# Router loaded once and replicated on TensorE, mixing matrices loaded by SyncE ahead of x, closing reordered, in an fp32 mixing-and-routing kernel

## The chip, the cores and the metric

One core of a Trainium2 chip. The metric is the device time of one execution in microseconds (us). Before and after are compared on the same chip; a profiled execution shows where the time goes.

## The reference, cut to what matters

x is (128, 64, 1024): 128 samples b, 64 channels, 1024 columns. A small network makes a 64x64 mixing matrix for each sample; the mixed rows go through a router over 64 experts, of which the 8 strongest are kept. All arithmetic is fp32.

```python
h = gelu(cond @ W0 + b0); h = gelu(h @ W1 + b1)
att = softmax(h @ W2 + b2)                              # (128, 8)
agg_w = einsum('bk,koi->boi', att, weight)              # (128, 64, 64)
agg_b = att @ bias_k                                    # (128, 64)
y = einsum('boi,bih->boh', agg_w, x) + agg_b[:, :, None]
flat = y.reshape(8192, 1024)
scores = softmax(flat @ router.T + router_bias)         # (8192, 64)
w, idx = top_k(scores, 8)
out = x + flat * w.sum() + scatter(w, idx) @ expert_bias
```

The kernel does not form y for the router: it computes x @ router.T first (z below) and mixes z with agg_w, which is the same sum in another order. The bias agg_b then adds agg_b times the sum of each router row (`r_sum`), and router_bias.

## The kernel before, in words

Two samples make one tile of 128 rows, so there are 64 tiles j (512 KB each) in 8 groups g of 8. For each group:

- VectorE turns the x tiles in 32x32 blocks into `xT_sb` (`turn`, L349), one half of the columns after the other. There is one buffer for each half, so a half of the next group waits until TensorE is done with this one.
- TensorE multiplies with `rT4` in 32-row strips (`make_half`, L473), 128 matmuls a half, into all four banks of `p_ps`. `rT4` is the router transposed in blocks and has the same contents on each strip of 32 partitions, four copies.
- ScalarE copies that (`keep_zp`, L237), TensorE transposes it (`make_z`, L483), ScalarE copies z (`keep_z`, L245), GpSimd adds z's two halves (L227), TensorE mixes it with the sample's matrix (`make_logits`, L498).
- VectorE adds the logit bias that GpSimd has made (L405), takes the softmax with ScalarE's exponentials (L256), the eight largest (L415, L422) and the weights that make the output: `shares` (L443), `w_sum`, `out_bias` and `aT_own` (L447).
- TensorE transposes the shares (`make_sT`, L489), ScalarE copies them (`keep_sT`, L252), and TensorE makes the output tiles, two at a time (`out_pair`, L523 to L529); ScalarE scales each into `out_sb` (`keep_out`, L264), and SyncE stores it. Output tiles before the last two groups have two homes in `out_ps`; those of the last two also use `p_ps`.

Every engine's program is written out by hand and runs in its order; all waits are on semaphores. SyncE's queue loads cond, W0, the router (L169), 16 tiles of x, the expert bias (two loads of 64 partitions), 10 more tiles of x (26 slots in all), and after that alternates: tile j+26 when output j is made, then the store of output j. ScalarE's queue loads the small rows and W1, W2; GpSimd's the mixing matrices (L200) and their bias (L201).

The router is read four times from memory, into all 128 partitions, in two parts of 32 experts:

```python
sp.dma_start(router_rep[part], router[Q * part:Q * part + Q, :].unsqueeze(0).to_broadcast([NQ, Q, H]))
```

VectorE transposes each part (`turn_router`, L360): the first in front of the softmax of the mixing network, the second inside it (L376 to L385). GpSimd then adds the columns of `rT4` in five steps (L211, L215) to the sums of the router's rows, which a matmul spreads over the partitions (L577).

The network's attention is transposed (L560), copied (L295) and spread by GpSimd over the eight slices of a matrix (`att_diag`, L207). With it TensorE makes the mixing matrices: of the first 16 tiles at once (early, L565, into `p_ps`, copied at L299), of the other 48 in eight slices (late, `make_late`, L541, copied at L273), of which four come before the first group and four inside it. The row terms (L574 to L577, copied at L305) carry the router's row sums, the router bias and agg_b.

In a group g from 2 on TensorE's order is: first half of g, third output pair of group g-2, second half of g, fourth pair of g-2, transposed shares of g-1, z of g, first pair of g-1, logits of g, second pair of g-1. In the last group (g = 7) the logits stand right behind z, ahead of the first pair of group 6; the third pair of group 6 comes behind that, then the shares of group 7 and all its pairs.

## Time and profile before

| | us |
|---|---|
| median of 3 runs | 258.19 (257.14 to 261.79) |
| the profiled execution | 257.23 |
| its span, first to last instruction | 255.4 |
| TensorE busy | 216.1 (85% of the span) |
| VectorE busy | 152.9 (60%) |
| ScalarE busy | 114.2 (45%) |
| GpSimd busy | 40.9 (16%) |

The profiled execution's time has 1.8 us outside the span. Engines in the profile: PE is TensorE's matmuls, PEld its weight loads, DVE VectorE, ACT ScalarE, POOL GpSimd, SP SyncE; SPq is SyncE's issuing of DMAs. Some matmuls leave two records: the 8 of L565 stand as x16. "Idle before" names what ended the wait.

### The profile page before, as it was taken

To read this page: it belongs to the slowest core of one execution; us is meant where nothing else is said; L and a number is where in the kernel's file an instruction comes from. 1 tells how busy PE (TensorE), PEld (TensorE's weight loads), DVE (VectorE), ACT (ScalarE), POOL (GpSimd) and SP (SyncE) were. 2 spreads that over 40 slices of the span, in tenths; PEclk is the share of its full clock that TensorE was granted. 3 is DMA by queue.
4 is the path that set the end of the run, shared out by engine and by line. 5 is a ranking of instruction groups with operands and counts; after the bars stand their busy time and mean duration, and the time that the engine had idled before them with its cause. 6 is when DMAs were issued, how large, how long until landed. Compare 5 with 4: busy or idle time off the path is not lost.

```text
span 255.4 us, 8018 instructions
## 1 busy us (share of the span) xinstructions
PE 216.1 (85%) x3508; PEld 120.2 (47%) x3508; DVE 152.9 (60%) x432; ACT 114.2 (45%) x124; POOL 40.9 (16%) x42
## 2 busy tenths in 40 slices
PE   3400498777999999999999999999999998699992
PEld 1300366467653545556555555555554554454330
DVE  3020794589989596929892889098839820391002
ACT  2200071323534377238533843384356437166772
POOL 5000472050230014001400140024003200100000
PEclk9999999999999999999999999999999999799998
DMA  5999999952098979999998999899975632248577
GB/s 98 222 207 212 401 346 368 325 206 85 22 316 301 330 262 369 376 339 312 351 404 284 325 373 343 280 345 364 371 259 223 242 153 96 86 166 325 226 298 303
DMA packets 19922, 69.69 MB, mean 273 GB/s; under 512 B 2398, under 2 KB 2784, under 8 KB 19888
## 3 DMA queue, kind: packets, MB, share of 16 engines
q1 hardware_dynamic: 19432, 68.82, 77.3%
q0 software_dynamic: 160, 0.30, 0.7%
q8 instruction: 27, 0.44, 0.7%
q10 hardware_dynamic: 296, 0.07, 0.1%
q14 instruction: 7, 0.06, 0.1%
HBM read 35.62 MB, written 33.55 MB: 271 GB/s over the span
## 4 chain that ended last, share of the span: by engine, by line
PE 66%; SPq 12%; issue 9%; DMA 7%; DVE 3%; POOL 1%; POOLq 1%; ACT 0%; DVEq 0%
PE out_ps L523 30%; PE p_ps L473 17%; SPq L164 11%; DMA x_sb<-in_x_dram 7%; PE out_ps L525 4%; PE p_ps L523 3%; PE p_ps L498 3%; PE p_ps L489 2%; PE p_ps L483 2%; DVE xT_sb L349 1%; PE out_ps L527 1%; PE p_ps L525 1%; DVE out_sb L457 1%; PE out_ps L529 1%; POOL logit_bias L224 1%
## 5 line engine op out<-in xcount | busy, mean ns | idle before, releaser
L523 PE MATMUL out_ps<-x_sb,aT_own 64*64 64x512 f32 x228 | 106.7, 600 | 0.1
L529 PE MATMUL out_ps<-x_sb,aT_own 64*64 64x512 f32 x228 | 106.8, 602 | 0.0
L527 PE MATMUL out_ps<-experts_sb,sT_sb 64*64 64x512 f32 x212 | 99.6, 604 | 0.4 <-issue 0.4
L525 PE MATMUL out_ps<-experts_sb,sT_sb 64*64 64x512 f32 x212 | 99.8, 604 | 0.0
L349 DVE STREAM_TRANSPOSE xT_sb<-x_sb 128x1024 f32<-128x1024 f32 x64 | 74.5, 1215 | 31.9 <-DMA x_sb<-in_x_dram 28.3
L264 ACT ACTIVATE out_sb<-out_ps,out_bias,w_sum 128x1024 f32<-128x1024 f32 (+1 forms) x57 | 65.9, 1191 | 51.4 <-PE out_ps L529 51.3
L473 PE MATMUL p_ps<-xT_sb,rT 32*64 32x256 f32 x2048 | 60.2, 378 | 2.4 <-issue 2.0
L473 PEld LDWEIGHTS p_ps<-xT_sb,rT 32*64 32x64 f32 x2048 | 47.1, 131 | 20.0 <-issue 14.2
L523 PEld LDWEIGHTS out_ps<-x_sb,aT_own 64*64 64x64 f32 x228 | 28.2, 134 | 50.0 <-issue 37.1
L227 POOL TENSOR_TENSOR z_halves<-z_halves 128x512 f32<-128x512 f32 x8 | 10.2, 1275 | 130.6 <-ACT z_halves L245 130.6
L529 PEld LDWEIGHTS out_ps<-x_sb,aT_own 64*64 64x64 f32 x228 | 28.2, 135 | 0.0
L525 PEld LDWEIGHTS out_ps<-experts_sb,sT_sb 64*64 64x64 f32 x212 | 26.0, 135 | 3.7 <-issue 3.7
L527 PEld LDWEIGHTS out_ps<-experts_sb,sT_sb 64*64 64x64 f32 x212 | 26.1, 135 | 2.1 <-issue 2.1
L237 ACT ACTIVATE zp_sb<-p_ps 128x1024 f32<-128x1024 f32 x8 | 8.2, 1024 | 25.1 <-PE p_ps L473 25.1
L405 DVE TENSOR_TENSOR scores<-p_ps,logit_bias 128x512 f32<-128x512 f32 x8 | 5.4, 677 | 18.5 <-PE p_ps L498 18.5
L256 ACT ACTIVATE scores<-scores 128x512 f32<-128x512 f32 x8 | 5.0, 630 | 23.3 <-DVE scores L410 23.3
L560 PE MATMUL out_ps<-ident,out_sb 128*128 128x128 f32 x1 | 0.5, 474 | 17.5 <-DVE out_sb L385 17.5
L360 DVE STREAM_TRANSPOSE rT<-out_sb 128x1024 f32<-128x1024 f32 x2 | 2.5, 1246 | 21.2 <-DMA out_sb<-L_ffn_router_weight_dram 21.2
L498 PE MATMUL p_ps<-z_halves,aT_all 64*64 64x64 f32 x256 | 9.4, 225 | 5.0 <-POOL z_halves L227 5.0
L529 PE MATMUL p_ps<-x_sb,aT_own 64*64 64x512 f32 x28 | 13.5, 592 | 0.0
L523 PE MATMUL p_ps<-x_sb,aT_own 64*64 64x512 f32 x28 | 13.5, 591 | 0.0
L498 PEld LDWEIGHTS p_ps<-z_halves,aT_all 64*64 64x64 f32 x256 | 9.1, 139 | 9.2 <-POOL z_halves L227 8.5
(102 smaller groups left out, 272.7 us busy)
## 6 DMA issues: line engine op xcount, KB each, us to landing
x_sb<-in_x_dram SPq DMA_DIRECT2D x64, 512.0 KB, 7.2
out_dram<-out_sb SPq DMA_DIRECT2D x62, 512.0 KB, 4.8
out_sb<-L_ffn_router_weight_dram SPq DMA_DIRECT2D x2, 512.0 KB
out_dram<-out_sb SPq DMA_DIRECT2D x4, 256.0 KB, 2.5
experts_sb<-n_L_ffn_expert_bias_dram SPq DMA_DIRECT2D x2, 256.0 KB, 12.0
out_sb<-in_L_cond_weight_dram POOLq DMA_DIRECT2D x2, 128.0 KB, 6.1
out_sb<-in_cond_dram SPq DMA_DIRECT2D x1, 64.0 KB, 1.8
out_sb<-in_L_cond_W_dram ACTq DMA_DIRECT2D x1, 64.0 KB
```

The source lines that it names most:

```text
L164: sp.dma_start(x_sb[:, j % SLOTS, :], x_tiles[j]).then_inc(x_loaded[j % SLOTS], 16)
L227: pool.tensor_tensor(z_sb, z_sb, z_halves[:, :, 1, :], ALU.add).then_inc(z_kept, 1)
L237: nc.scalar.activation(zp_sb[:].rearrange("p t (q r) -> p q t r", q=NQ), p_ps[:].rearrange("p (q n) -> p q n", q=NQ)[:, :, 0:Q * GT].rearr ...
L264: nc.scalar.activation(out_sb[:, j % OT, cols], out_bank(j)[:, cols], ACT.Identity, bias=out_bias[:, j % KEEP:j % KEEP + 1], scale=w_sum[: ...
L349: last = nc.vector.transpose(xT_sb[:, half, :, t:t + 2, :].rearrange("p c t r -> p t c r"), x_sb[:, j % SLOTS:j % SLOTS + 2, H // 2 * half ...
L405: nc.vector.tensor_tensor(scores[:, 0:n], logit_ps[:, 0:NE * n].rearrange("p (t e) -> p t e", t=n), logit_bias[:, 0:n], ALU.add).then_inc( ...
L473: last = nc.tensor.matmul(p_ps[NE * s:NE * s + NE, BANK * q:BANK * q + Q * GT], rT4[Q * q:Q * q + Q, HB // 2 * half + 2 * m + s, :], xT_sb ...
L498: last = nc.tensor.matmul(logit_ps[rows, NE * t:NE * t + NE], aT_all[rows, FIRST[g] + t, :], z_sb[rows, t, :], start=True, stop=True)
L523: nc.tensor.matmul(into[low, to_a], aT_own[low, own, :], x_sb[low, s, to_a], start=first, stop=last)
L525: nc.tensor.matmul(into[low, to_b], sT[high, own_high, low], experts_sb[high, to_b], start=first, stop=last)
L527: nc.tensor.matmul(into[high, to_a], sT[low, own_low, high], experts_sb[low, to_a], start=first, stop=last)
L529: done = nc.tensor.matmul(into[high, to_b], aT_own[high, own, :], x_sb[high, s, to_b], start=first, stop=last)
```

## The change

- The router is loaded once, 64 rows to 64 partitions. TensorE transposes it in eight blocks (`rT_sb`), and four matmuls of 512 columns with selection matrices (`select`, made by GpSimd from the identity) write its four copies into `p_ps`; ScalarE copies them to `rT4` in two steps. VectorE no longer turns the router.
- The sums of the router's rows come from one VectorE reduction (`r_total`), spread by one matmul. GpSimd's five additions are gone.
- The mixing matrices and their bias are loaded by SyncE, behind the router and ahead of x; b0 is loaded ahead of W1.
- The early matrices, row terms and late slices use other banks, so that `p_ps` is free for the router copies; late slices 1 and 2 wait for the early copies, slice 3 for the copy of the row terms, and the row terms move behind slice 0.
- In the last group both halves come first, then the third pair of group 5, the shares of group 6, z, the fourth pair of group 5, the logits, and the first three pairs of group 6. ScalarE's order follows, and the transposed shares of group 6 have a buffer of their own.

```diff
-        router_rep = [out_sb[:, 1, :], out_sb[:, 2, :]]
+        router_sb = out_sb[0:NE, 1, :]
+        rT_sb = out_sb[:, 2, 0:HC * NE].rearrange("p (c e) -> p c e", c=HC)
+        select = out_sb[:, 2, HC * NE:].rearrange("p (b q r) -> p b q r", b=NQ, q=NQ)
@@ SyncE
-            for part in range(2):
-                sp.dma_start(router_rep[part], router[Q * part:Q * part + Q, :].unsqueeze(0).to_broadcast([NQ, Q, H])).then_inc(router_loaded[part], 16)
+            sp.dma_start(router_sb, router).then_inc(router_loaded, 16)
+            for p in range(PAIR):
+                rows = slice(C * p, C * p + C)
+                sp.dma_start(w_rows[rows, :, p, :], w_koi.rearrange("k (s g) i -> (k s) g i", g=GS)).then_inc(mats_loaded, 16)
+                sp.dma_start(bias_rows[rows, p, :],
+                               bias_k.unsqueeze(1).to_broadcast([K, OS, C])).then_inc(mats_loaded, 16)
             for j in range(2 * GT):
                 load_x(j)
@@ GpSimd
-            for p in range(PAIR):
-                rows = slice(C * p, C * p + C)
-                pool.dma_start(w_rows[rows, :, p, :], w_koi.rearrange("k (s g) i -> (k s) g i", g=GS)).then_inc(mats_loaded, 16)
...
-            pool.wait_ge(rT4_ready, 2)
-            pool.tensor_tensor(r_part, rT4[0:Q, 0:width, :], rT4[0:Q, width:HB, :], ALU.add).then_inc(r_part_added, 1)
...
+            pool.wait_ge(consts_set, 3)
+            pool.tensor_copy(select, ident[:].rearrange("p (b r) -> p b r", r=Q).unsqueeze(2).to_broadcast([P, NQ, NQ, Q])).then_inc(select_set, 1)
@@ ScalarE
+            def keep_rT4(half):
+                act.wait_ge(rT4_done, half + 1)
+                nc.scalar.activation(rT4[:].rearrange("p (c b) e -> p b c e", b=NQ)[:, 2 * half:2 * half + 2],
+                                     p_ps[:, 2 * BANK * half:2 * BANK * (half + 1)].rearrange("p (b c e) -> p b c e", b=2, c=HC),
+                                     ACT.Copy).then_inc(rT4_kept, 1)
...
             nc.scalar.activation(act_warm[:], ones[:, 0:1], ACT.Exp)
+            act.wait_ge(rT_done, 1)
+            nc.scalar.activation(rT_sb, p_ps[:, 0:BANK].rearrange("p (c e) -> p c e", c=HC), ACT.Copy).then_inc(rT_kept, 1)
             act.wait_ge(net_dve, 3)
             nc.scalar.activation(att_exp[:], att_shifted[:], ACT.Exp).then_inc(net_act, 1)
+            keep_rT4(0)
             act.wait_ge(net_pe, 5)
...
+            keep_rT4(1)
@@ ScalarE, the last group
+            keep_zp(NG - 1)
+            keep_pair(NG - 3, 2)
+            keep_z(NG - 1)
+            keep_sT(NG - 2, 0)
+            keep_sT(NG - 2, 1)
+            keep_pair(NG - 3, 3)
+            exponentials(NG - 1)
+            keep_pair(NG - 2, 0)
+            keep_pair(NG - 2, 1)
             keep_pair(NG - 2, 2)
@@ VectorE
-            turn_router(0)
+            dve.wait_ge(router_loaded, 16)
+            nc.vector.tensor_reduce(r_total[:], router_sb, AX.X, ALU.add).then_inc(r_total_ready, 1)
             dve.wait_ge(net_pe, 4)
...
-            turn_router(1)
@@ TensorE
+            def make_rT4(half):
+                for b in (2 * half, 2 * half + 1):
+                    last = nc.tensor.matmul(p_ps[:, BANK * b:BANK * (b + 1)], select[:, b].rearrange("p q r -> p (q r)"),
+                                            rT_sb.rearrange("p c e -> p (c e)"), start=True, stop=True)
+                last.then_inc(rT4_done, 1)
+
             def make_late(s):
+                if s in (1, 2):
+                    pe.wait_ge(early_kept, s)
+                if s == 3:
+                    pe.wait_ge(small_kept, 1)
...
             nc.tensor.matmul(h2_ps, w1_sb, h1T_sb, start=False, stop=True).then_inc(net_pe, 1)
+            pe.wait_ge(router_loaded, 16)
+            for c in range(HC):
+                last = nc.tensor.transpose(p_ps[:, NE * c:NE * c + NE], router_sb[:, P * c:P * c + P], ident[0:NE, 0:NE])
+            last.then_inc(rT_done, 1)
             pe.wait_ge(net_loaded[2], 32)
...
             nc.tensor.matmul(att_ps, h2T_sb, w2_sb[:], start=False, stop=True).then_inc(net_pe, 1)
+            pe.wait_ge(rT_kept, 1)
+            pe.wait_ge(select_set, 1)
+            make_rT4(0)
             pe.wait_ge(net_dve, 6)
             nc.tensor.transpose(attT_ps, wide, ident[:]).then_inc(net_pe, 1)
+            make_rT4(1)
...
+            pe.wait_ge(r_total_ready, 1)
+            nc.tensor.matmul(terms_ps[:, 0:NE], r_total[:].to_broadcast([NE, P]), ident[0:NE, 0:NE], start=True, stop=True).then_inc(small_done, 1)
+            for s in range(1, 4):
+                make_late(s)
+            pe.wait_ge(rT4_kept, 2)
             make_half(0, 0)
@@ TensorE, the last group
+            make_half(NG - 1, 0)
+            make_half(NG - 1, 1)
+            out_pair(NG - 3, 2)
+            pe.wait_ge(zp_kept, NG)
+            make_sT(NG - 2)
+            make_z(NG - 1)
+            out_pair(NG - 3, 3)
+            make_logits(NG - 1)
+            out_pair(NG - 2, 0)
+            out_pair(NG - 2, 1)
             out_pair(NG - 2, 2)
             pe.wait_ge(out_kept, TAIL + 4)
             make_sT(NG - 1)
```

## Rows read from the trace of the kernel before

**Rows 1.** The page, part 2: GB/s moved in 40 equal slices of the span.
```profile
GB/s 98 222 207 212 401 346 368 325 206 85 22 316 301 330 262 369 376 339 312 351 404 284 325 373 343 280 345 364 371 259 223 242 153 96 86 166 325 226 298 303
```

**Rows 2.** Windows: stretch, its length, busy us of each engine, PEclk, DMA share, GB/s.
```profile
1.00:3.00 2.00, 0.31 (x1) 0.18 (x1) 1.64 (x5) 0.00 (x0) 1.71 (x4) 1.00 0.37 96
6.00:16.00 10.00, 2.63 (x8) 2.00 (x8) 0.00 (x0) 1.76 (x3) 0.00 (x0) 1.00 1.02 211
...
26.00:36.00 10.00, 6.71 (x23) 4.98 (x23) 8.76 (x10) 3.53 (x6) 6.27 (x7) 1.00 1.03 410
36.00:40.00 4.00, 4.00 (x74) 2.77 (x80) 2.46 (x3) 2.61 (x4) 2.32 (x2) 1.00 1.03 250
...
66.00:199.00 133.00, 132.06 (x2253) 69.91 (x2256) 100.76 (x270) 67.40 (x69) 22.83 (x18) 1.00 0.89 318
```

**Rows 3.** The chain that ended last, 0 to 56 us: start, duration, what.
```profile
6.56 6.47 SPq L164
...
31.24 17.48 DMA x_sb<-in_x_dram
```

**Rows 4.** Timeline of VectorE, head: start, duration, instruction, idle before and its releaser.
```profile
16.16 1.25 DVE L360 STREAM_TRANSPOSE rT<-out_sb 128x1024 f32<-128x1024 f32 x1 [12.70 <-DMA out_sb<-L_ffn_router_weight_dram]
...
26.23 1.25 DVE L360 STREAM_TRANSPOSE rT<-out_sb 128x1024 f32<-128x1024 f32 x1 [8.51 <-DMA out_sb<-L_ffn_router_weight_dram]
...
28.61 2.37 DVE L349 STREAM_TRANSPOSE xT_sb<-x_sb 128x1024 f32<-128x1024 f32 x2 [0.57 <-DMA x_sb<-in_x_dram]
...
54.49 0.65 DVE L405 TENSOR_TENSOR scores<-p_ps,logit_bias 128x512 f32<-128x512 f32 x1
```

**Rows 5.** Timeline of TensorE, head (same columns).
```profile
9.49 0.59 PE L556 MATMUL out_ps<-scores,ones 1*128 1x8 f32 x2 [0.81 <-DMA scores<-in_L_cond_b_dram]
...
29.76 3.76 PE L565 MATMUL p_ps<-sT_sb,out_sb 128*128 128x128 f32 x16 [1.20 <-POOL sT_sb L207]
33.31 2.56 PE L541 MATMUL out_ps<-sT_sb,out_sb 128*128 128x384 f32 x4
...
36.88 1.56 PE L541 MATMUL out_ps<-sT_sb,out_sb 128*128 128x384 f32 x4
38.37 5.17 PE L473 MATMUL p_ps<-xT_sb,rT 32*64 32x256 f32 x177
45.19 2.41 PE L473 MATMUL p_ps<-xT_sb,rT 32*64 32x256 f32 x79 [1.64 <-issue]
...
55.29 5.01 PE L473 MATMUL p_ps<-xT_sb,rT 32*64 32x256 f32 x176 [0.32 <-DVE scores L405]
```

**Rows 6.** Timeline of ScalarE, head (same columns).
```profile
10.31 0.20 ACT L289 ACTIVATE act_warm<-ones 128x1 f32<-128x1 f32 x1
...
31.85 1.09 ACT L299 ACTIVATE aT_all<-p_ps 128x512 f32<-128x512 f32 x1 [2.79 <-PE p_ps L565]
...
47.70 1.02 ACT L237 ACTIVATE zp_sb<-p_ps 128x1024 f32<-128x1024 f32 x1 [8.32 <-PE p_ps L473]
```

**Rows 7.** DMA issues: tensor, queue, count, size of one, median us to landing.
```profile
out_sb<-in_cond_dram SPq DMA_DIRECT2D x1, 64.0 KB, 1.8
```

**Rows 8.** Closing: window at the lower clock; then timeline rows of TensorE, GpSimd and VectorE.
```profile
219.30:222.20 2.90, 2.90 (x42) 1.98 (x46) 1.20 (x2) 0.00 (x0) 0.00 (x0) 0.59 0.02 6
...
199.66 3.71 PE L473 MATMUL p_ps<-xT_sb,rT 32*64 32x256 f32 x128
...
206.89 3.71 PE L473 MATMUL p_ps<-xT_sb,rT 32*64 32x256 f32 x128
...
217.99 1.26 POOL L227 TENSOR_TENSOR z_halves<-z_halves 128x512 f32<-128x512 f32 x1 [18.27 <-ACT z_halves L245]
...
219.30 1.43 PE L498 MATMUL p_ps<-z_halves,aT_all 64*64 64x64 f32 x29 [3.21 <-POOL z_halves L227]
...
228.83 0.20 DVE L443 COPY shares<-shares 128x64 f32<-128x64 f32 x1
...
232.34 1.09 PE L489 MATMUL p_ps<-ident,shares 128*128 128x128 f32 x8
```

More of the change, by code:

```diff
@@ L24 @@
 HB = H // Q
+HC = H // P
 BANK = 512
@@ L78, in adaln_ffn_kernel @@
         ident_pair = sb("ident_pair", [P, C])
+        r_total = sb("r_total", [NE, 1])
         ones = sb("ones", [P, P])
@@ L104, in adaln_ffn_kernel @@
         h2_ps, att_ps = out_ps[1][:, 0:B], out_ps[1][:, BANK:BANK + K]
-        attT_ps, terms_ps = out_ps[0][:, 0:B], p_ps[:, 2 * BANK:2 * BANK + 2 * NE + NJ]
-        early_ps = p_ps[:, 0:2 * BANK]
-        late_ps = [out_ps[s // HH][:, BANK * (s % HH):BANK * (s % HH + 1)] for s in range(2 * HH)]
+        attT_ps, terms_ps = out_ps[0][:, 0:B], out_ps[0][:, BANK:BANK + 2 * NE + NJ]
+        late_ps = [out_ps[0][:, 0:BANK], out_ps[1][:, 0:BANK], out_ps[1][:, BANK:2 * BANK], out_ps[0][:, BANK:2 * BANK]]
         cond_loaded = sem("cond_loaded")
@@ L111, in adaln_ffn_kernel @@
         mats_loaded = sem("mats_loaded")
[L112 removed]
+        router_loaded, rb_loaded = sem("router_loaded"), sem("rb_loaded")
         experts_loaded = sem("experts_loaded")
@@ L120, in adaln_ffn_kernel @@
         attT_kept, early_diag, late_diag = sem("attT_kept"), sem("early_diag"), sem("late_diag")
-        rT4_ready, r_part_added = sem("rT4_ready"), sem("r_part_added")
+        rT_done, rT_kept = sem("rT_done"), sem("rT_kept")
+        rT4_done, rT4_kept = sem("rT4_done"), sem("rT4_kept")
+        select_set, r_total_ready = sem("select_set"), sem("r_total_ready")
         small_done, small_kept = sem("small_done"), sem("small_kept")
@@ L153, in sT_of @@
         def sT_of(g):
-            return sT_last if g == NG - 1 else sT_sb[:]
+            return sT_closing[:, g - NG + 2] if g >= NG - 2 else sT_sb[:]
         def sT_bank(g):
@@ L197, in _ @@
             pool.memset(ones[:], 1.0).then_inc(consts_set, 1)
-            for p in range(PAIR):
-                rows = slice(C * p, C * p + C)
-                pool.dma_start(w_rows[rows, :, p, :], w_koi.rearrange("k (s g) i -> (k s) g i", g=GS)).then_inc(mats_loaded, 16)
-                pool.dma_start(bias_rows[rows, p, :],
-                               bias_k.unsqueeze(1).to_broadcast([K, OS, C])).then_inc(mats_loaded, 16)
+            pool.wait_ge(consts_set, 3)
+            pool.tensor_copy(select, ident[:].rearrange("p (b r) -> p b r", r=Q).unsqueeze(2).to_broadcast([P, NQ, NQ, Q])).then_inc(select_set, 1)
             pool.wait_ge(dve_consts, 1)
@@ L208, in _ @@
                                    own_slice[:].unsqueeze(2).to_broadcast([P, OS, n]), ALU.mult).then_inc(diag_set, 1)
-            width = HB // 2
-            pool.wait_ge(rT4_ready, 2)
-            pool.tensor_tensor(r_part, rT4[0:Q, 0:width, :], rT4[0:Q, width:HB, :], ALU.add).then_inc(r_part_added, 1)
-            for n in range(1, R_STEPS):
-                width //= 2
-                pool.wait_ge(r_part_added, n)
-                pool.tensor_tensor(r_part[:, 0:width], r_part[:, 0:width], r_part[:, width:2 * width], ALU.add).then_inc(r_part_added, 1)
             pool.wait_ge(small_kept, 1)
@@ L248, in keep_sT @@
                 act.wait_ge(sT_done, 2 * g + part + 1)
-                if 1 <= g < NG - 1:
+                if 1 <= g < NG - 2:
                     act.wait_ge(out_done, FIRST[g])
@@ L314, in _ @@
             keep_late(7)
-            for g in range(1, NG):
+            for g in range(1, NG - 1):
                 if g >= 2:
@@ L356, in turn @@
                     turn_pair(g, half, pair)
-            def turn_router(part):
-                dve.wait_ge(router_loaded[part], 16)
-                nc.vector.transpose(rT4[:, :, Q * part:Q * part + Q], router_rep[part].rearrange("p (c r) -> p c r", r=Q)).then_inc(rT4_ready, 1)
             for p in range(PAIR):
@@ L564, in _ @@
             for s in range(GS):
-                last = nc.tensor.matmul(early_ps[:, P * s:P * s + P], w_rows[:, s, :, :].rearrange("p a i -> p (a i)"),
+                last = nc.tensor.matmul(out_ps[1][:, P * s:P * s + P], w_rows[:, s, :, :].rearrange("p a i -> p (a i)"),
                                         att_diag[:, :, 0:EARLY], start=True, stop=True)
@@ L575, in _ @@
             nc.tensor.matmul(terms_ps[:, 2 * NE:], rows_b, att_diag[:, 0, :], start=True, stop=True)
-            pe.wait_ge(r_part_added, R_STEPS)
-            nc.tensor.matmul(terms_ps[:, 0:NE], ones[0:Q, :], r_part[:, 0, :], start=True, stop=True).then_inc(small_done, 1)
-            make_late(2)
-            make_late(3)
-            pe.wait_ge(rT4_ready, 2)
-            pe.wait_ge(early_kept, HH)
-            pe.wait_ge(small_kept, 1)
+            pe.wait_ge(r_total_ready, 1)
+            nc.tensor.matmul(terms_ps[:, 0:NE], r_total[:].to_broadcast([NE, P]), ident[0:NE, 0:NE], start=True, stop=True).then_inc(small_done, 1)
+            for s in range(1, 4):
+                make_late(s)
+            pe.wait_ge(rT4_kept, 2)
             make_half(0, 0)
@@ L590, in _ @@
             make_late(7)
-            for g in range(1, NG):
+            for g in range(1, NG - 1):
                 make_half(g, 0)
```

24 lines of the change are left out of this document (6 added, 18 removed).

## The prediction

> **What bounds the kernel now.** I read the page's slices first: the GB/s row shows some 210 GB/s in the second to fourth slice, 400 after that, and little around slices 10 and 11 [rows 1]. Then the windows, to see which engine each stretch belongs to [rows 2]: from 66 to 199 us TensorE is busy 132.06 of 133 us, so only work taken from TensorE would gain there; from 6 to 16 us it is busy 2.63 of 10, while the DMA engines are booked full at 211 GB/s, and from 26 us on the same engines move 410 GB/s.
>
> The chain that ended last says what the head waits for [rows 3]: it runs through SyncE's issue queue (one x issue was held for 6.47 us) and then through an x landing at 48.7 us. VectorE's timeline says why [rows 4]: it is in order, and its first router transpose starts at 16.16 us, the second at 26.23. The softmax of the mixing network sits between and behind them, and the first x tiles are there only at 28.61. The two router parts are 512 KB each and land 10.1 us apart, which is 52 GB/s, an eighth of 410. That is four of sixteen engines at half rate, and the router's access pattern has an outermost size of 4 (four copies). My reading is that the router sits on a few engines, and that every x tile, spread over all engines, is complete only when its share behind the router has landed on those few. The Trainium skill, page "DMA: Bandwidth & Descriptors", section "Why a DMA increments its semaphore by 16 and not by 1", has this as a rule: the engine count is the largest number up to 16 that divides the slowest dimensions of both sides. By it the old router ran on 4 engines and the new one (64 rows) runs on 16; the old bias load by SyncE would take 8. The arithmetic of the rows agrees.
>
> In the closing the timeline shows TensorE idle for 3.21 us in front of the last group's logits, waiting for GpSimd's addition at 217.99, and the granted clock down to 0.59 in the 2.9 us after it (the level below full speed is 1.2 GHz) [rows 8].
>
> **The change, part by part.** All times are of the profiled execution: span 255.4 us, time 257.23, which is 0.96 below the median of 258.19. Gains are taken from 257.23.
>
> *Loads.* 1 MB of router becomes 256 KB. It goes to 64 partitions, as the expert bias does, whose stretch ran at 250 GB/s [rows 2]: 1.0 us. The matrices move from GpSimd's queue to SyncE's, ahead of x: two loads of 128 KB and two of 16 KB, in pieces of 256 B (64 x 8 and 64 a side, 1152 in all, 72 an engine). No row shows such pieces. The nearest is cond, 128 pieces of 512 B, landed in 1.8 us [rows 7]. Below, the bytes alone at 410 GB/s are 0.7 us; above, if all of cond's 1.8 us were its 8 pieces an engine, 72 would take 16 us. I take 2.5 us, from 1:3 us, where pieces of 512 B moved with the engines 37% busy at 96 GB/s [rows 2], thus 260 GB/s when busy, and half that for half the size. The page's section "Why small descriptors are slow" would give a 256 B piece 11 cycles instead of 8; by that the matrices take about 1.0 us, and the sum does not change. SyncE issues four more loads first (about 0.5 us each, the slope of its other issues), so x begins at some 6 us and, at 410 GB/s, lands a tile every 1.28 us: x7 near 17, x15 near 27, against 28.61 for x1 now. The x issues queued behind have this cover: nothing reads x before VectorE is through the softmax (13 us below).
>
> *Network.* Two router transposes (1.25 us each) and, more, their waits leave VectorE; a reduction of 1024 columns (about 1.2 us) comes in, under the waits for b1. The attention logits end at about 10.6 now (the bias row starts at 9.49, after 0.81 of waiting for b2, and a partner of its size, 0.59, follows) [rows 5]. Eight transposes go in front: eight took 1.09 us at full speed (L489) [rows 8], double at half speed, less 0.8 us in which TensorE waits for b2 anyway: 12.0. Softmax adds about 1.3 (an estimate from the short VectorE steps behind 26.23). b1 and b2 are single rows that came late, and with the pile gone they may come earlier: worth 0 to 2.9, I take 1.0 at the end.
>
> *Replication.* Four matmuls of 512 columns. Two of 384 columns (four records) took 2.56 us at 33.31 and 1.56 at 36.88 [rows 5], so TensorE ran at half speed for about 6 us after its idleness though the granted clock reads 1.00. For two of 512 that makes 3.4 or 2.1 us. ScalarE has its copy of the transposed router ready at about 11.4 (warm-up done at 10.5, then most of a 1.02 us copy for half its columns) [rows 6]. Then: first pair 12.0 to 15.4; transposed attention, queued behind it, to 15.9; second pair to 18.6. ScalarE copies the first pair (1.02) ahead of the attention: 16.9; GpSimd's product, an estimated 0.6 (half of its 1.26 us addition, for a quarter of the columns), to 17.5. Its selection copy, 0.5 to 1.6 us early on, hides under the network. Eight early products took 3.76 us at half speed [rows 5], 2.2 now with TensorE dense since 12: 20.8. Last early copy, 512 columns, 1.09 [rows 6]: 21.9; one late copy and the row terms, 384 and 192 columns, by the same rate 1.2: 23.1; the fourth late product, which newly waits for the row terms, 0.78: 23.9. VectorE's transposes (13.3 plus seven of 1.2) are done before that, so the first half starts at 23.9 instead of 38.37: **14.5 us**. All at full speed with an early b2 gives 20.5, all at half speed 26.5. GpSimd's tree of router sums, which stood in front of the row terms, is gone with it; the reduction that replaces it is long done.
>
> *To the second group.* From 38.37 to 55.29 are 16.9 us [rows 5], with VectorE's scores (54.49) last because x15 was late. TensorE's own chain is two halves 7.3, copy 1.02, transposes 1.1, copy 1.02, addition 1.3, logits 1.2 (1.43 at the lower clock [rows 8]), late products 1.6, gaps 0.7: 15.2. The 1.64 us issue stall in front of the second part of the first halves may return; I count half of it: 16.0, **0.9 us** gained. Behind that each instruction has the same order up to the last group, and the x ring stands earlier relative to the work, not later: 0.
>
> *Closing.* The second half moves ahead of one output pair; that pair covers the copy of zp, and the next one covers the copy (1.02) and addition (1.26) of z. A half and a pair are 7.23 us between the two L473 rows [rows 8], so a pair is 3.6. From logits to the last L489 are 13.04 us; at full speed 1.0 plus three pairs, 11.8: 1.2 lost to the clock. Gain 3.21 + 1.2 = **4.4 us**. The shares, ready 9.5 us after the logits start at present (228.83), still precede the three pairs' end. What may be late next is the output copies: two pairs now follow with only the logits between, on two banks, so up to 0.8 us of stall; the closing is worth 0 to 4.6.
>
> Sum: 14.5 + 1.0 + 0.9 + 4.4 = 20.8; 257.2 - 20.8 = **236.4 us**.
>
> **The rivals.**
> *A, x stays slow.* If the 211 GB/s were not the router's doing, x would keep 2.5 us a tile: x15 near 46, scores 5.8 us behind it as now (54.49 after 48.7), the second group at 52.6. Gain 2.7 + 4.4: 250.1 us. For it: x was halved on all engines, not on four. Against: the rate doubles just when the second part lands.
> *B, the short pieces hold x back (slower).* x queues behind 72 pieces on each engine. With p us a piece, x15 lands at 4 + 72p + 20.5, scores 5.8 later. The head loses more than the closing's 4.4 when that exceeds 58.9, so from p = 0.40 on; at 0.5 the scores come at 66.3, 11.8 late: 264.6 us. Against: cond allows at most 0.22 a piece, latency included. The page's rule on pieces under 512 B points this way but not this far.
> *C, the closing gives nothing*, the copies of ScalarE holding the banks: 240.8 us. For it: ScalarE is in order and gets five copies in a row; against: each is 1.2 us to a pair's 3.6 for two.
> *D, the TensorE path is the new bound*, at half speed throughout and with the b rows as late as now: 26.5 to the first half, 16.9 to the second group: 241 us.
>
> **How the numbers follow.** Forecast 0.70, A 0.08, B 0.03, C 0.09, D 0.10. The forecast's own range is 232 to 240, from 20.5 to 26 for the first half and 3.6 to 4.6 in the closing. The range 231 to 243 takes in C and D, with a little more on both sides for the early b rows and for C and D together, and leaves out A and B. About 2% is what a measurement of this kernel tells from no change. Faster: all but B and a third of A, 0.94; same 0.035; slower 0.025.
>
> **What would show it.** Right: 400 GB/s from some 6 us on; no VectorE wait on the router past 8 us; first L473 between 21 and 26 us and the second group's near 40; x waits gone from VectorE before 30 us; no idle over 1 us in front of the last group's logits and a granted clock of 1.00 there. Wrong: x landing 2.5 us apart (A) or not before 30 us (B), TensorE idle between output pairs of the closing (C), matmuls of 512 columns at 1.7 us each all through (D).

## The result, and the profile after

The changed kernel takes 239.37 us (median of 4 runs, 237.58 to 240.71) beside 259.11 for the kernel before in the same session: a ratio of 0.926 [0.915, 0.936], 7.4% faster. The forecast was 236.4 with a range of 231 to 243. The profiled execution took 240.71 us, with a span of 238.8 against 255.4. Some executions, of either kernel, are disturbed, a few us longer at a lower clock: ratios leave them out, medians and ranges don't, and three of the four runs of experiment 1 (which therefore has no ratio) and the profiles of experiments 1 and 4 are of such executions.

The page of the kernel after, granted clock and GB/s in 40 slices of 5.97 us, and the instruction queue:

```profile
span 238.8 us, 8045 instructions
...
PEclk9999999979979999999999999999999999999999
...
GB/s 126 373 418 408 334 393 407 51 3 240 402 139 282 303 368 397 321 290 371 399 283 294 357 402 327 311 343 377 340 196 207 267 43 176 178 282 250 310 290 282
...
q8 instruction: 28, 0.46, 0.8%
```

Where [rows 1] had 222, 207 and 212 in slices two to four, here are 373, 418 and 408. The windows (columns as in [rows 2]) say the same, and show two stretches in which the clock is halved:

```profile
6.00:16.00 10.00, 9.72 (x31) 5.51 (x31) 7.21 (x11) 4.40 (x9) 1.19 (x2) 1.00 1.01 391
...
37.28:58.72 21.44, 19.37 (x377) 12.20 (x379) 19.79 (x55) 8.60 (x11) 6.29 (x5) 0.92 0.45 155
58.72:87.38 28.66, 26.82 (x440) 13.63 (x443) 18.34 (x53) 12.76 (x14) 3.94 (x4) 0.94 0.82 289
47.90:51.30 3.40, 3.40 (x18) 2.12 (x20) 3.40 (x4) 1.92 (x3) 0.29 (x1) 0.50 0.02 5
65.00:68.40 3.40, 3.40 (x20) 1.05 (x16) 3.12 (x4) 0.00 (x0) 0.00 (x0) 0.50 0.50 201
```

In the first, 6 to 16 us, TensorE is busy 9.72 of 10 us, where it was 2.63 [rows 2]. The chain that ended last has no SyncE issue and no x landing in it any more [rows 3]; it starts with a bias row, goes on through ScalarE's second table load (L292), and holds issue stalls of TensorE (idle time for which the profile shows no cause):

```profile
2.15 3.32 DMA scores<-in_L_cond_b_dram
...
7.37 1.28 ACT L292
...
25.85 1.29 issue
...
44.41 0.56 issue
...
62.34 1.83 issue
```

TensorE's timeline, head (L548 is the replication, L591 the early products, L481 the halves):

```profile
8.53 0.59 PE L580 MATMUL out_ps<-w_sb,out_sb 128*128 128x8 f32 x2
9.40 3.78 PE L548 MATMUL p_ps<-out_sb 128*128 128x512 f32 x4 [0.28 <-ACT out_sb L294]
12.97 0.42 PE L585 MATMUL out_ps<-ident,out_sb 128*128 128x128 f32 x1
13.19 2.17 PE L548 MATMUL p_ps<-out_sb 128*128 128x512 f32 x4
15.29 2.02 PE L591 MATMUL out_ps<-sT_sb,out_sb 128*128 128x128 f32 x16
...
21.11 4.74 PE L481 MATMUL p_ps<-xT_sb,rT 32*64 32x256 f32 x161
27.14 2.85 PE L481 MATMUL p_ps<-xT_sb,rT 32*64 32x256 f32 x95 [1.29 <-issue]
...
37.28 7.13 PE L481 MATMUL p_ps<-xT_sb,rT 32*64 32x256 f32 x240
44.97 0.69 PE L481 MATMUL p_ps<-xT_sb,rT 32*64 32x256 f32 x16 [0.56 <-issue]
47.03 1.13 PE L497 MATMUL out_ps<-ident,shares 128*128 128x128 f32 x8 [1.37 <-ACT zp_sb L234]
```

The first half starts at 21.11 instead of 38.37, the second group (group 1) at 37.28 instead of 55.29 [rows 5]. VectorE's timeline, against [rows 4], has one reduction under the b1 wait. The x turns of group 0 run without a wait on x to speak of; in group 1 VectorE waits 2.16 us for x14 and x15, until 30.59. TensorE doesn't feel that: the scores (L413) end at 36.92, and group 1 follows at 37.28 without idle time:

```profile
5.54 1.21 DVE L383 TENSOR_REDUCE r_total<-out_sb 64x1 f32<-64x1024 f32 x1 [1.97 <-DMA out_sb<-L_ffn_router_weight_dram]
...
10.46 6.93 DVE L361 STREAM_TRANSPOSE xT_sb<-x_sb 128x1024 f32<-128x1024 f32 x6
17.57 2.37 DVE L361 STREAM_TRANSPOSE xT_sb<-x_sb 128x1024 f32<-128x1024 f32 x2 [0.18 <-DMA x_sb<-in_x_dram]
...
30.59 5.75 DVE L361 STREAM_TRANSPOSE xT_sb<-x_sb 128x1024 f32<-128x1024 f32 x5 [2.16 <-DMA x_sb<-in_x_dram]
36.26 0.66 DVE L413 TENSOR_TENSOR scores<-p_ps,logit_bias 128x512 f32<-128x512 f32 x1
```

In the closing, GpSimd's addition and VectorE's first step behind the logits, and the window of the last group, answer to [rows 8]. No row of TensorE has an idle time over 0.2 us in that window, and the clock stays at 1.00:

```profile
201.68 1.28 POOL L224 TENSOR_TENSOR z_halves<-z_halves 128x512 f32<-128x512 f32 x1 [14.10 <-ACT z_halves L242]
```
```profile
205.18 0.69 DVE L413 TENSOR_TENSOR scores<-p_ps,logit_bias 128x512 f32<-128x512 f32 x1 [11.25 <-PE p_ps L506]
```
```profile
187.58:215.55 27.97, 27.97 (x466) 15.11 (x466) 15.13 (x85) 15.29 (x16) 1.28 (x1) 1.00 0.46 183
```

The balance, by the starts of the groups' first halves. Up to group 1: 55.29 - 37.28 = 18.0 us gained. From there to the last group's first half: 199.66 - 55.29 = 144.4 before and 187.58 - 37.28 = 150.3 after, 5.9 lost. From that half to the last group's transposed shares: 232.34 - 199.66 = 32.7 before, 28.0 after, 4.7 gained. Behind that 0.2 is lost. Together 18.0 - 5.9 + 4.7 - 0.2 = 16.6, the difference of the spans.

The 5.9 us is the open question of this result: groups 1 and 2 took 21.44 and 28.66 us, where they took 18.94 (55.29 to 74.23) and 26.27 (74.23 to 100.50) before. That is 4.9 us. Two half-clock stretches of 3.4 us cost 1.7 each, and the stalls are 0.56 and 1.83: together 5.8, which is more than the loss, because before was not clean there either (TensorE stalled 0.41 us ahead of 80.15 in group 2, and waited 0.33 us longer for zp). Another 1.6 is in group 6 (26.04 against 24.43), where a stall of 0.48 stands; the three groups between came out 0.6 shorter (74.16 against 74.73). The wait for zp at 45.66 (1.37) is no loss: before had 1.70 at that place.

### The profile page after: what moved, and what is told of

It is laid out like the page before. It is cut to its first block, busy times and chain, and to the rows that moved or that the text cites. A ratio compares the mean times of both kernels' runs of the same rounds, so it can differ in the third digit from the quotient of the medians.

```text
span 238.8 us, 8045 instructions
## 1 busy us (share of the span) xinstructions
PE 222.2 (93%) x3524; PEld 120.0 (50%) x3524; DVE 151.3 (63%) x431; ACT 116.2 (49%) x127; POOL 33.8 (14%) x34
## 4 chain that ended last, share of the span: by engine, by line
PE 90%; ACT 2%; issue 2%; DMA 1%; DVE 1%; ACTq 1%; POOL 1%; DVEq 0%
PE out_ps L531 39%; PE p_ps L481 25%; PE p_ps L531 5%; PE p_ps L491 3%; PE p_ps L506 3%; PE p_ps L497 3%; PE out_ps L533 2%; PE p_ps L548 2%; PE out_ps L559 2%; DMA scores<-in_L_cond_b_dram 1%; PE out_ps L535 1%; PE out_ps L537 1%; ACT zp_sb L234 1%; PE out_ps L591 1%; DVE out_sb L465 1%
## 5 line engine op out<-in xcount | busy, mean ns | idle before, releaser
L531 PE MATMUL out_ps<-x_sb,aT_own 64*64 64x512 f32 x228 | 108.2, 606 | 0.0
L537 PE MATMUL out_ps<-x_sb,aT_own 64*64 64x512 f32 x228 | 108.1, 606 | 0.0
L535 PE MATMUL out_ps<-experts_sb,sT_sb 64*64 64x512 f32 x192 | 91.5, 611 | 0.5 <-issue 0.5
L533 PE MATMUL out_ps<-experts_sb,sT_sb 64*64 64x512 f32 x192 | 91.7, 612 | 0.0
L481 PE MATMUL p_ps<-xT_sb,rT 32*64 32x256 f32 x2048 | 60.5, 377 | 3.8 <-issue 3.7
L481 PEld LDWEIGHTS p_ps<-xT_sb,rT 32*64 32x64 f32 x2048 | 46.8, 131 | 21.7 <-issue 15.6
L535 PEld LDWEIGHTS out_ps<-experts_sb,sT_sb 64*64 64x64 f32 x192 | 23.6, 135 | 0.1
L533 PEld LDWEIGHTS out_ps<-experts_sb,sT_sb 64*64 64x64 f32 x192 | 23.4, 135 | 0.4 <-issue 0.3
L535 PE MATMUL out_ps<-experts_sb,xT_sb 64*64 64x512 f32 x36 | 17.3, 592 | 0.0
L533 PE MATMUL out_ps<-experts_sb,xT_sb 64*64 64x512 f32 x36 | 17.3, 592 | 0.0
L413 DVE TENSOR_TENSOR scores<-p_ps,logit_bias 128x512 f32<-128x512 f32 x8 | 5.4, 677 | 13.9 <-PE p_ps L506 13.7
L535 PE MATMUL p_ps<-experts_sb,xT_sb 64*64 64x512 f32 x28 | 13.5, 591 | 0.0
L533 PE MATMUL p_ps<-experts_sb,xT_sb 64*64 64x512 f32 x28 | 13.5, 591 | 0.0
## 6 DMA issues: line engine op xcount, KB each, us to landing
experts_sb<-n_L_ffn_expert_bias_dram SPq DMA_DIRECT2D x2, 256.0 KB, 16.6
```

What stands on the lines that cost most here:

```text
L481: last = nc.tensor.matmul(p_ps[NE * s:NE * s + NE, BANK * q:BANK * q + Q * GT], rT4[Q * q:Q * q + Q, HB // 2 * half + 2 * m + s, :], xT_sb ...
L531: nc.tensor.matmul(into[low, to_a], aT_own[low, own, :], x_sb[low, s, to_a], start=first, stop=last)
L533: nc.tensor.matmul(into[low, to_b], sT[high, own_high, low], experts_sb[high, to_b], start=first, stop=last)
L535: nc.tensor.matmul(into[high, to_a], sT[low, own_low, high], experts_sb[low, to_a], start=first, stop=last)
L537: done = nc.tensor.matmul(into[high, to_b], aT_own[high, own, :], x_sb[high, s, to_b], start=first, stop=last)
```

## The experiments

**1. Was it the few engines?** The kernel before, with nothing changed but that each router part is issued as four loads of 32 rows:

```diff
-                sp.dma_start(router_rep[part], router[Q * part:Q * part + Q, :].unsqueeze(0).to_broadcast([NQ, Q, H])).then_inc(router_loaded[part], 16)
+                for q in range(NQ):
+                    sp.dma_start(router_rep[part][Q * q:Q * q + Q, :], router[Q * part:Q * part + Q, :]).then_inc(router_loaded[part], 16)
...
```

VectorE waits for all four loads of a part.

> The kernel before with one edit: each of the two router loads is issued as four loads of 32 rows to 32 partitions, the same 1 MB in all, the same VectorE transposes, the same closing. Theory (the old loads sat on a few DMA engines because of their outermost size of 4, and every x tile waited for those few): the stretch 6 to 16 us moves well over 300 GB/s, the second router transpose starts before 11 us instead of 26.23, the first L473 starts near 23 us instead of 38.37, and the time falls by 11 to 17 us, to 242 to 248. So most of the change's gain needs neither the single load nor TensorE's replication. Rival (reading the router four times is what costs, on whatever engines): 200 GB/s until the router has landed, the first L473 after 33 us, less than 5 us gained.

Measured: 245.74 us (median of 4, 240.81 to 247.78), beside 258.01 for before. VectorE, then TensorE, then the page's GB/s:

```profile
7.45 1.25 DVE L361 STREAM_TRANSPOSE rT<-out_sb 128x1024 f32<-128x1024 f32 x1 [3.97 <-DMA out_sb<-L_ffn_router_weight_dram]
10.36 1.25 DVE L361 STREAM_TRANSPOSE rT<-out_sb 128x1024 f32<-128x1024 f32 x1 [1.35 <-DMA out_sb<-L_ffn_router_weight_dram]
```
```profile
22.50 5.17 PE L474 MATMUL p_ps<-xT_sb,rT 32*64 32x256 f32 x177
```
```profile
GB/s 154 310 409 409 387 331 409 183 0 116 318 325 287 325 379 377 308 306 377 381 309 312 362 372 288 308 365 399 337 222 180 175 175 172 4 226 296 269 294 298
```

The same megabyte of router, in other pieces, is turned at 7.45 and 10.36 instead of 16.16 and 26.23, x moves at up to 409 GB/s, and the first half starts at 22.50. The megabyte was not the trouble; the form of the two loads was. That this form sits on four engines is worked out and not seen, since the trace doesn't name a transfer's engine. A part is 128 pieces of 4 KB, 32 on each of four engines. By the trace's record of transfers the median piece of before took 0.31 us from 6 to 26 us, so 32 in a row make 9.9 us, and the parts come 10.1 us apart [rows 4]. On 16 engines they would make 2.5. But four in five of all pieces of that stretch took over 0.25 us, and most of them are x's (in after the median is 0.16 us from 8 to 16 us), so "four engines" is not the whole of it: why pieces elsewhere took twice as long too, no run here shows. The rule of the Trainium skill (page "DMA: Bandwidth & Descriptors", section "Why a DMA increments its semaphore by 16 and not by 1"), by which 32 rows to 32 partitions use 16 engines and an outermost size of four uses 4, agrees with this run; what such a load does to the transfers behind it is the runs' own: 207 to 222 GB/s for everything [rows 1], against 409.

In this profile group 1 starts at 40.38, 14.9 us earlier than in before, and the middle gives 2.8 of that back: 147.2 us from there to the last group against 144.4, with a stall of 1.99 us in group 1 and a lower clock behind it. The quickest of the four runs, 240.81, is 17 us under before's median.

**2. The same with the closing of after**, so that of the change only the single load, the replication on TensorE and the places of the matrices and of b0 are missing (of the closing, TensorE's part stands here; ScalarE's order and the buffer of the shares follow as in the change):

```diff
+            make_half(NG - 1, 0)
+            make_half(NG - 1, 1)
+            out_pair(NG - 3, 2)
...
+            make_z(NG - 1)
+            out_pair(NG - 3, 3)
+            make_logits(NG - 1)
```

> The kernel of e1_router_spread with the closing of the kernel after, so all of the change but the single load, the replication on TensorE, GpSimd's matrix loads moved and b0 moved. Theory: 4 to 5 us under e1_router_spread, 238 to 244, level with the kernel after within 3 us; if TensorE's replication is worth something by itself, the kernel after is over 3 us faster than this one. Rival (the closing gives nothing by itself): equal to e1_router_spread.

Measured: 238.21 us (237.44 to 239.48), ratio 0.926 [0.920, 0.932], level with after (239.37, ratio 0.926). TensorE:

```profile
21.73 5.14 PE L480 MATMUL p_ps<-xT_sb,rT 32*64 32x256 f32 x177 [0.41 <-DVE xT_sb L356]
...
40.31 5.40 PE L480 MATMUL p_ps<-xT_sb,rT 32*64 32x256 f32 x128 [2.06 <-DVE scores L412]
```

So by the total the gain is to be had with eight plain loads instead of two replicating ones; the single load and the replication on TensorE buy nothing that shows in it. In the trace group 1 does start 3.0 us later than in after (40.31 against 37.28), and the middle gives it back (145.7 us to the last group against 150.3). TensorE waits 2.06 us for VectorE there. That is not for the router turns as such: VectorE stood idle behind them, waiting for x14 and x15, which came at 33.52 where after has 30.59:

```profile
33.52 5.75 DVE L356 STREAM_TRANSPOSE xT_sb<-x_sb 128x1024 f32<-128x1024 f32 x5 [3.19 <-DMA x_sb<-in_x_dram]
```

For the closing, 4 to 5 us were expected between experiments 1 and 2. It is 7.5 by the medians, 2.6 from experiment 1's quickest run, and 5.1 in the traces from the last group's first half to the end (55.7 and 50.7).

**3. The queue of the matrices.** After, with the four loads back on GpSimd's queue:

```diff
@@ SyncE
-                sp.dma_start(w_rows[rows, :, p, :], w_koi.rearrange("k (s g) i -> (k s) g i", g=GS)).then_inc(mats_loaded, 16)
...
@@ GpSimd
+                pool.dma_start(w_rows[rows, :, p, :], w_koi.rearrange("k (s g) i -> (k s) g i", g=GS)).then_inc(mats_loaded, 16)
...
```

> The kernel after with the matrices and their bias issued from GpSimd's queue again, in front of the selection copy, and x issued right behind the router. Theory: nothing reads the matrices before about 15 us and they land by 9, x is 2 us earlier and not needed; so within 1% of the kernel after (239.4), the first L473 at 21 to 22 us. Rival (the queue matters): the matrices land after 15 us behind x, the early products L591 wait for them, and the time is over 2 us longer.

Measured: 238.51 us (237.19 to 239.32), ratio 0.926 [0.920, 0.933]; the first half starts at 21.11, to the hundredth where after has it. The move to SyncE's queue is worth nothing.

**4. The closing.** After, with the last two groups in the order of before (ScalarE's part and the buffer follow it):

```diff
-            for g in range(1, NG - 1):
+            for g in range(1, NG):
...
-            make_half(NG - 1, 0)
-            make_half(NG - 1, 1)
-            out_pair(NG - 3, 2)
...
```

> The kernel after with the closing of the kernel before (order of TensorE and ScalarE, buffer of the shares of group 6). Theory: from the last group's first L481 to its transposed shares 32.7 us instead of 28.0, a pause of 3.2 us before the last logits and the lower clock behind it; 4.4 to 5.1 us slower than e10_after_again. Rival (the closing hides behind the stores anyway): less than 2 us slower.

Measured: 241.25 us (239.85 to 248.31), ratio 0.932 [0.924, 0.939]; after, on the same chip, 238.44 (experiment 5). The pause is back to the hundredth [rows 8]:

```profile
210.12 1.28 PE L500 MATMUL p_ps<-z_halves,aT_all 64*64 64x64 f32 x29 [3.21 <-POOL z_halves L224]
```

From the last group's first half to the end of the span this profile needs 56.0 us (190.47 to 246.5), before 55.7 and after 51.2: 4.8 us for the closing by the traces. By the medians it is 2.8, and the two ratios differ by 0.011 while their intervals reach 0.007 and 0.008 to each side and overlap: the pause and its half clock are shown, their price in the medians is not settled.

**5. After once more**, for the loss in the middle:

> The kernel after, unchanged, so that the next three are measured beside it on one chip. Both theories: 237 to 241 us, ratio 0.92 to 0.93, first L481 at 21 us, a stall of TensorE at the same places of the program (behind 112 and behind 240 of the 256 matmuls of group 1's halves), of other lengths.

Measured: 238.44 us (236.06 to 239.65), ratio 0.921 [0.913, 0.929]. The profiled execution took 236.06. TensorE in group 1, and the window from group 1 to the last group:

```profile
38.05 3.28 PE L481 MATMUL p_ps<-xT_sb,rT 32*64 32x256 f32 x112
41.51 4.42 PE L481 MATMUL p_ps<-xT_sb,rT 32*64 32x256 f32 x144 [0.19 <-issue]
47.31 1.06 PE L497 MATMUL out_ps<-ident,shares 128*128 128x128 f32 x8 [1.37 <-ACT zp_sb L234]
```
```profile
38.05:182.92 144.87, 141.42 (x2529) 77.97 (x2528) 110.42 (x315) 72.23 (x76) 25.62 (x20) 1.00 0.86 305
```

Same kernel, no half clock, and the middle takes 144.9 us, as before (144.4). The loss comes and goes with the execution; the medians of 239.4 and 238.4 beside this execution's 236.06 say that most carry some of it. The 1.37 us pause for zp is there too, so that pause alone doesn't bring the clock down.

**6. Filling the pause.** After, with three idle matmuls of 256 columns (nothing reads their result) ahead of the wait for zp in group 1 (the two theories: the pause at 45.66 lowers the clock, or the stalls do):

```diff
+                if g == 1:
+                    for n in range(3):
+                        nc.tensor.matmul(out_ps[0][:, 0:BANK // 2], ident[:], x_sb[:, FIRST[1], 0:BANK // 2], start=True, stop=True)
```

> The kernel after with three idle matmuls of 256 columns (128 partitions, the result is not read) in front of group 1's wait for the copy of zp, where TensorE is idle for 1.37 us at 45.66 and its clock is at 0.5 from 47.90 to 51.31. Theory (the two pauses of 0.56 and 1.37 us close together brought the clock down): no row of half clock near 48 to 51 us, the fourth transposes L491 and the first outputs at full speed, about 1.7 us gained. Rival (the clock falls for another reason, or falls later): the half clock is still there or has moved, less than 0.7 us gained.

Measured: 235.70 us (235.14 to 238.00), ratio 0.918 [0.910, 0.925]. TensorE, then the stretch at the lower clock:

```profile
43.73 5.83 PE L481 MATMUL p_ps<-xT_sb,rT 32*64 32x256 f32 x144 [2.77 <-issue]
49.49 1.56 PE L627 MATMUL out_ps<-x_sb,ident 128*128 128x256 f32 x6
```
```profile
44.47:47.88 3.41, 3.41 (x79) 3.41 (x71) 3.41 (x13) 0.00 (x0) 0.00 (x0) 0.50 0.05 19
```

The filler is in place, no pause follows it, and yet the clock was halved, before the filler, behind a stall of 2.77 us. So a stall, where it is long, is enough; in after the first half-clock stretch stood behind a stall and the pause together (0.56 and 1.37; in experiment 3 it was 1.39 and 1.37), the second behind a stall of 1.83. The median is 2.7 us below experiment 5's, which was run on another chip; by the ratios it is 0.8, and the intervals overlap. The profiled execution is the slowest of the four. The other three took 235.1 to 235.9 at a mean granted clock of 0.996 to 1.000 (here 0.992), so the clock fell less in them or not at all. Whether the filler did that is not shown: the executions of after range from 0.986 to 0.999.

**7. What the stalls are.** They stand behind 112 and 240 of group 1's 256 matmuls (128 apart, 256 instructions with the weight loads) and behind 125 of group 2's. The page's instruction queues hold 0.46 + 0.06 MB for 8045 instructions, 65 bytes each, so a 16.4 KB packet (0.46 MB in 28) is about 256 instructions: the theory was that TensorE waits for its own code, late behind x on the same DMA engines. After, with x16 to x25 held back until group 1's halves are done:

```diff
+            sp.wait_ge(zp_done, 2)
             for j in range(2 * GT, SLOTS):
                 load_x(j)
```

> The kernel after; SyncE waits for the end of group 1's two halves before it issues x tiles 16 to 25, so no x load is under way while TensorE runs these halves (37 to 45 us). Theory (TensorE's stalls inside the halves are its next instructions arriving late behind x loads on the DMA engines): the stalls behind 112 and 240 matmuls of group 1 together are under 0.4 us, against 0.7 to 2.8 in the three kernels seen, and the half clock near 45 to 51 us is gone or comes from the wait for zp alone; 0 to 2 us gained if VectorE's transposes of group 2 do not become late. Rival (the stalls are TensorE's own, whatever the loads): they stay at 0.5 us or more.

Measured: 245.82 us (243.18 to 247.95), ratio 0.949 [0.941, 0.957]: slower than after, where 0 to 2 us of gain were expected. TensorE:

```profile
38.03 7.16 PE L482 MATMUL p_ps<-xT_sb,rT 32*64 32x256 f32 x256
...
66.59 6.61 PE L482 MATMUL p_ps<-xT_sb,rT 32*64 32x256 f32 x128 [9.95 <-DVE scores L414]
```

The mechanism is borne out: without x loads, group 1's 256 matmuls are one row without a stall, here and in experiment 8. The price was wrong: x16 to x23 come too late for group 2, which waits 9.95 us, and then the clock is at 0.50 from 58.9 to 72.5. The packets fit it, by the trace's record of transfers: here the one for these matmuls ran from 36.55 to 37.43, ahead of them (the only packet on any queue in that microsecond), and nothing stalled. In after, one ran from 24.76 to 25.79 among 132 packets of data, and the stall ended at 27.14; in experiment 6, 41.18 to 42.21 and 43.73; in group 2 of after, 61.99 to 62.95 and 64.18; in group 6, 170.19 to 172.58 (2.4 us for one packet) and 173.90. Each stall ends 1.2 to 1.5 us after such a packet.

**8. Both**, held x and filler:

```diff
+            sp.wait_ge(zp_done, 2)
...
+                if g == 1:
+                    for n in range(3):
...
```

> e5_hold_x with the three idle matmuls of e4_filler_in_group_1. Theory (two causes, late instructions and the wait for zp, each enough to bring the clock down): no half clock between 14 us and the end and 2 to 4 us under e10_after_again. Rival (one of them is enough to undo the loss): no better than e4_filler_in_group_1, 235.7.

Measured: 246.29 us (245.06 to 248.23), ratio 0.955 [0.948, 0.962]. Group 1 has no stall and no pause, and group 2 waits 9.47 us for x: as experiment 7, a miss for the same reason.

**9. The gap without the late x.** x16 to x23 are issued ahead of the experts' bias, and only x24 and x25 wait for group 1's halves:

```diff
-            for j in range(2 * GT):
+            for j in range(3 * GT):
                 load_x(j)
...
-            for j in range(2 * GT, SLOTS):
+            sp.wait_ge(zp_done, 2)
+            for j in range(3 * GT, SLOTS):
```

> The kernel after with SyncE's early loads in another order: x tiles 0 to 23, then the expert bias, then tiles 24 and 25 only when group 1's halves are done. VectorE's transposes of group 2 have their tiles before 38 us, so nothing becomes late as it did in e5_hold_x; the loads are over at about 40 us. Theory (late instructions behind x loads): the stalls of group 1's halves, 0.2 to 2.8 us in the kernels seen, are under 0.5 us together and the half clock that starts between 43 and 48 us in five of seven profiles is gone; 1 to 3 us under e10_after_again (238.4), 235 to 237.5. Rival (the stalls come by chance and the order does not matter): 238 to 239.5.

Measured: 236.75 us (234.93 to 240.19), ratio 0.916 [0.911, 0.920]. The profile (234.93) has no half clock in the middle and no stall in group 2, and one of 0.96 us behind 112 matmuls of group 1, where under 0.5 was expected. The time is 1.7 us under experiment 5's by the medians, on another chip, and 1.3 by the ratios, whose intervals overlap: a gain is likely and not settled.

**10. That order with the filler:**

```diff
+            sp.wait_ge(zp_done, 2)
+            for j in range(3 * GT, SLOTS):
...
+                if g == 1:
+                    for n in range(3):
+                        nc.tensor.matmul(out_ps[0][:, 0:BANK // 2], ident[:], x_sb[:, FIRST[1], 0:BANK // 2], start=True, stop=True)
```

> e11_x_before_experts with the three idle matmuls of e4_filler_in_group_1 in front of group 1's wait for zp. They also move TensorE's later instructions by twelve places, after which e4 had no stall in the first half of group 2 (1.3 to 2.1 us in the others). Theory: 0 to 3 us under e11, 233.5 to 236.5, no half clock after 14 us. Rival (the filler does nothing once group 1 has no stall): equal to e11.

Measured: 236.70 us (234.65 to 239.25), ratio 0.912 [0.908, 0.917]. TensorE:

```profile
42.66 4.15 PE L482 MATMUL p_ps<-xT_sb,rT 32*64 32x256 f32 x144 [1.51 <-issue]
46.74 1.56 PE L628 MATMUL out_ps<-x_sb,ident 128*128 128x256 f32 x6
```

A stall of 1.51 us and no half clock. While TensorE stood still the DMA engines were nearly idle:

```profile
41.15:42.66 1.51, 0.00 (x1) 0.00 (x0) 1.48 (x15) 0.00 (x0) 0.00 (x0) 1.00 0.02 8
```

So a stall doesn't need x loads beside it. Its packet ran from 39.96 to 41.18, when the loads were thinning out (73 GB/s), and the stall ended 1.5 us behind it; that the loads ahead had kept the packet waiting is a reading that fits, not shown. This is the fastest kernel by ratio, 8.8% under before, where after is at 7.4 and 7.9%, but its interval overlaps both of after's a little; against experiment 9 it is the same within the intervals, so the filler adds nothing that shows.

**11. VectorE's turns under that order:** experiment 2 with the order and the filler of 10 (against before, beside the closing):

```diff
+                for q in range(NQ):
+                    sp.dma_start(router_rep[part][Q * q:Q * q + Q, :], router[Q * part:Q * part + Q, :]).then_inc(router_loaded[part], 16)
-            for j in range(2 * GT):
+            for j in range(3 * GT):
...
+                if g == 1:
+                    for n in range(3):
...
```

> e7_spread_and_closing (VectorE turns the router, four loads a part over all engines, GpSimd's matrix loads) with the order of loads and the filler of e12_order_and_filler. Theory (the replication on TensorE is worth nothing in time): within 2 us of e12. Rival (VectorE's two router turns, 2.5 us, delay group 0's scores, 2.06 us of TensorE idle before group 1 in e7): 2 to 4 us slower than e12.

Measured: 239.29 us (238.34 to 240.24), ratio 0.928 [0.925, 0.932], 2.6 us slower than 10. Here the single load and the replication on TensorE together are worth something: this profile has a stall of 2.77 us at 42.0 and half clock from 44.3 to 47.7, about 1.3 + 1.7 us more than 10's, and with the first half at 21.48 and group 1 at 38.29 (10: 21.41 and 37.88) the head itself differs by 0.4. The wait of experiment 2 in front of group 1 is gone: with the new order x14 and x15 came at 31.82. Five of the six executions have a mean granted clock of 0.988 to 0.993, and five of the six of experiment 10 have 0.995 to 0.999, so the lower clock is the rule here and not an accident of one execution; why the stall in front of it is longer stays open.

## Why the prediction was right, and where a size was off

*The few engines:* that the replicating loads held x back was right, and is shown by experiment 1. The count of four rests on the arithmetic there, and the half rate, which the prediction took into its 52 GB/s without a reason, has none yet. Rival A (x stays slow) falls: x0 to x5 are turned from 10.46 without a wait.

*Loads:* right in the total. The short pieces held nothing back; the bound of 16 us at the upper end was far off, and rival B fell. x7 came at 17.6 (17 was forecast), but x15 only near 30.6 instead of 27, so one sign of being right (no x wait of VectorE behind 30 us) was narrowly missed, at no cost to TensorE. The move of the matrices, which the sum left at nothing beyond that, is worth nothing (experiment 3).

*Network and replication:* 23.9 for the first half, 22.9 with the early b rows; it was 21.1. The path from the replication's first matmul to the first half was priced well, 12.0 to 23.9 by the forecast and 9.40 to 21.11 in the trace, 11.9 and 11.7. The step that was mis-sized is what stands ahead of it: the attention logits end at 9.1, not 10.6 (the b1 wait is 0.78 us; the 1.0 for early b rows was its expected part), and the eight transposes, priced at the way from 10.6 to 12.0, ran from 6.97 ahead of the logits and off the path. What the first pair waited for was ScalarE: its second table load (1.28 us from 7.37) stands ahead of its copy of the transposed router; moving that load was not tried. Within the path the first pair took 3.78 us where 3.4 was set, the second 2.17 at the other level. Rival D (half speed throughout) fell.

*To the second group:* 0.9 predicted; 16.92 before, 16.17 after, 0.75. The returning issue stall was counted at half of 1.64 and is 1.29.

*Closing:* 4.4 predicted, 4.7 in the trace (27.97 against 32.68), 4.8 against the old closing in the same head. The pause and the half clock behind it are gone as described, and the copies of ScalarE don't hold the next pair, so rival C falls. By medians it is 2.8 (experiment 4), which isn't reconciled with the traces.

*The middle:* counted at 0, "the x ring stands earlier relative to the work". This term failed: it cost 5.9 us in the profiled execution and 0.5 in another of the same kernel (experiment 5). The ring is earlier, but full-rate x loads now run while the halves of groups 1 and 2 are being fetched, and code arrives late behind them, sometimes long enough for the clock to fall. For group 1 this is shown by holding the loads back (experiments 7 and 8); for groups 2 and 6 it rests on the packets alone. In the kernel before, group 1's halves began at 55.29 and ran 7.24 us as one piece, with DMA down to 85 GB/s (slice ten of [rows 1]). The forecast had the stall of this kind in its rows (1.64 us at 45.19 [rows 5]), priced it once in the first group, and didn't ask where else the faster loads would meet it. Two terms were under-counted, the head by 1.6 and the closing by 0.3 us, and this one took 5.9: from 236.4 that is 240.4, and 240.71 was measured. That the median of 239.37 still lies in the range is in part luck: the range was widened for C and D, not for a loss in the middle.

Not settled: why a packet is sometimes 3 us later at the same place, when a stall halves the clock (1.51 didn't, nor one of 1.82 in experiment 3; 1.83 and 2.77 did), the first group's stall, which no version removed, and why x's pieces were slow beside the replicating loads.

## What to carry to other kernels

Look at the rate of all DMA while a slow load is under way, not only at that load: a transfer that sits on few engines delays everything that is spread over all of them, and splitting it into plain loads can be worth as much as a clever rewrite (here 12 of the 20 us by the medians, 15 by the start of group 1, with no other edit). When the head of a kernel gets faster, ask what the earlier loads will run beside, and take several executions before a difference in the middle is put down to the change. Holding loads back to protect one stage was paid in the next one (experiments 7 and 8); another order of them cost nothing, and its gain is within the noise (experiments 9 and 10).

## What the runs showed of the hardware that was not expected

- Dense TensorE streams of small matmuls can run out of code beside or right behind x loads: stalls of 0.2 to 2.8 us at places 128 matmuls apart, each ending 1.2 to 1.5 us after a 16 KB instruction packet, even with the DMA engines idle by then (8 GB/s in experiment 10).
- A long stall is paid twice: 3.4 us at half clock followed those of 1.83 and 2.77 us, 1.7 us more each time.
- At the head the granted clock reads 1.00 while the first pair of 512-column matmuls took 3.78 us and the same pair right behind it 2.17: the level there is to be read from the durations.
- 256 B pieces were no bottleneck here: all 288 KB of matrices, 1152 pieces, were issued between 2.25 and 4.9 us, and with them out of x's queue (experiment 3) VectorE's wait for x14 and x15 is no shorter, 2.39 us against 2.16.
- While the two replicating router loads ran, the median piece of 4 KB, x's among them, took 0.31 us, twice its 0.16 us in after, and the DMA engines were booked full at 211 GB/s [rows 2].
